# Loading x + h eight sub-blocks at a time in the last stage of a graph kernel, with packed tables

## The edit

Every turn loads x + h of eight consecutive node blocks, beginning at the node block of the turn's first sub-block, in one transfer of 512 KB, one turn ahead, into a ring of four such groups. Beside the ring stands a block of zeros. TensorE reads from a new table, four numbers of six bits to a word, which place of the ring (or the zeros) a sub-block takes, and the identity product goes first. SyncE's chunk numbers and ScalarE's destinations stand two to a word. The tables have 8 in place of 7 columns, and setup builds and writes the new ones.

```diff
-COLS = -(-SPANS // P)
+COLS = SL
+HELD = 4 * SL
+assert SPANS <= P * COLS
...
-            act.dma_start(xh_tab[NS * P:NS * P + P, :], wide[:, 0:P]).then_inc(tables_out, 16)
+            act.dma_start(xh_tab[NS * P:(NS + SL) * P, :].rearrange("(t p) f -> p t f", p=P),
+                          wide[:, 0:SL * P].rearrange("p (t f) -> p t f", f=P)).then_inc(tables_out, 16)
             act.wait_ge(tables_done, 1)
             act.nop(nofuse=True)
-            for k, frm in enumerate((sp_i[:, 1, :], sp_i[:, 2, :], sp_f[:, 7, :].bitcast(I32))):
-                act.dma_start(tabs[k, :].rearrange("(p c) -> p c", p=P), frm).then_inc(tables_out, 16)
-            act.dma_start(pwords.rearrange("(p c) -> p c", p=P), pr_i[:, 1, 0:1]).then_inc(tables_out, 16)
-            act.dma_start(pkeeps.rearrange("(p c) -> p c", p=P), pr_f[:, 3, :]).then_inc(tables_out, 16)
-            act.wait_ge(tables_out, 96)
+            tables = (("stab", sp_i[:, 1, 0:COLS // 2]), ("sdst", sp_i[:, 2, 0:COLS // 2]), ("sslot", sp_i[:, 5, 0:COLS // 4]),
+                      ("sblock", sp_i[:, 5, COLS // 4:COLS // 4 + 1]), ("skeep", sp_f[:, 7, :].bitcast(I32)),
+                      ("ptab", pr_i[:, 1, 0:1]), ("pkeep", pr_f[:, 3, :].bitcast(I32)))
+            for name, frm in tables:
+                act.dma_start(tabs[name].rearrange("(p c) -> p c", p=P), frm).then_inc(tables_out, 16)
+            act.wait_ge(tables_out, 16 + 16 * len(tables))
             act.nop(nofuse=True)
-            act.dma_start(g["ptab"][0:1, :], pwords.rearrange("(a n) -> a n", a=1)).then_inc(tables_out, 16)
-            act.dma_start(g["pkeep"][:, :], pkeeps.partition_broadcast(P)).then_inc(tables_out, 16)
-            act.dma_start(g["stab"][0:1, :], tabs[0:1, :]).then_inc(tables_out, 16)
-            act.dma_start(g["sdst"][0:1, :], tabs[1:2, :]).then_inc(tables_out, 16)
-            act.dma_start(g["skeep"][:, :].bitcast(I32), tabs[2, :].partition_broadcast(P)).then_inc(tables_out, 16)
-            act.wait_ge(tables_out, 176)
+            for name, frm in tables:
+                if name in ("skeep", "pkeep"):
+                    act.dma_start(g[name][:, :].bitcast(I32), tabs[name].partition_broadcast(P)).then_inc(tables_out, 16)
+                else:
+                    act.dma_start(g[name][0:1, :], tabs[name].rearrange("(a n) -> a n", a=1)).then_inc(tables_out, 16)
+            act.wait_ge(tables_out, 16 + 32 * len(tables))
...
+            step(v.scalar_tensor_tensor(sp_i[:, 1, 0:COLS // 2], sp_f[:, 9, 1:COLS:2], 2048.0, sp_f[:, 9, 0:COLS:2], ALU.mult, ALU.add))
+            step(v.tensor_scalar(sp_i[:, 5, :], sp_i[:, 0, :], HELD - SL, None, ALU.bitwise_and))
+            step(v.scalar_tensor_tensor(sp_f[:, 10, :], own, own[:, 0:1], sp_i[:, 5, :], ALU.subtract, ALU.add))
+            step(v.scalar_tensor_tensor(sp_f[:, 10, :], sp_f[:, 10, :], float(-HELD), sp_f[:, 8, :], ALU.add, ALU.mult))
+            step(v.tensor_scalar(sp_f[:, 10, :], sp_f[:, 10, :], float(HELD), None, ALU.add))
+            for i in range(3):
+                half = sp_f[:, 10, 3:COLS:4] if i == 0 else sp_f[:, 11, 0:COLS // 4]
+                step(v.scalar_tensor_tensor(sp_f[:, 11, 0:COLS // 4], half, 64.0, sp_f[:, 10, 2 - i:COLS:4], ALU.mult, ALU.add))
+            v.tensor_copy(sp_i[:, 5, 0:COLS // 4], sp_f[:, 11, 0:COLS // 4])
+            step(v.tensor_copy(sp_i[:, 5, COLS // 4:COLS // 4 + 1], own[:, 0:1]))
...
+            step(v.tensor_tensor(sp_f[:, 10, :], sp_f[:, 8, :], sp_f[:, 9, :], ALU.add))
+            v.scalar_tensor_tensor(sp_i[:, 2, 0:COLS // 2], sp_f[:, 10, 1:COLS:2], 1024.0, sp_f[:, 10, 0:COLS:2],
+                                   ALU.mult, ALU.add).then_inc(tables_done, 1)
...
-        xh = q.sb("sp_xh", [P, SL, P])
+        xh = q.sb("sp_xh", [P, 2 * HELD, P])
...
+            def load_own(k):
+                block_at = sp.value_load(g["sblock"][0:1, bass.ds(k, 1)], min_val=0, max_val=NS)
+                sp.wait_ge(xh_in, k * 16)
+                sp.nop(nofuse=True)
+                sp.dma_start(xh[:, bass.ds((k % 4) * SL, SL), :],
+                             xh_tab[bass.ds(block_at * P, SL * P), :].rearrange("(t p) f -> p t f", p=P)).then_inc(xh_in, 16)
+
             def body(k, first):
-                for j in range(SL):
-                    word = sp.value_load(g["stab"][0:1, bass.ds(k * SL + j, 1)], min_val=0, max_val=(TMAX - 1) * 512)
-                    chunk = sp.snap(word >> 9)
-                    row = sp.snap(word & 511)
-                    if not first:
-                        sp.wait_ge(added, k * SL + (j + 1 - SL))
-                        sp.nop(nofuse=True)
-                    sp.dma_start(meta[:, j, :], he_v[:, bass.ds(chunk, 1), META:META + 4].rearrange("p a f -> p (a f)")).then_inc(span_in[j], 16)
-                    sp.dma_start(xh[:, j, :], xh_tab[bass.ds(row * P, P), :]).then_inc(span_in[j], 16)
+                if first:
+                    sp.dma_start(xh[:, 0:SL, :], xh_tab[0:SL * P, :].rearrange("(t p) f -> p t f", p=P)).then_inc(xh_in, 16)
+                for j in range(0, SL, 2):
+                    word = sp.value_load(g["stab"][0:1, bass.ds(k * (SL // 2) + j // 2, 1)], min_val=0, max_val=TMAX * 2048 - 1)
+                    for i in range(2):
+                        chunk = nc.s_assert_within(sp.snap(word >> 11 if i else word & 2047), 0, TMAX - 1)
+                        if not first:
+                            sp.wait_ge(added, k * SL + (j + i + 1 - SL))
+                            sp.nop(nofuse=True)
+                        sp.dma_start(meta[:, j + i, :], he_v[:, bass.ds(chunk, 1), META:META + 4].rearrange("p a f -> p (a f)")).then_inc(span_in[j + i], 16)
+                    if j == 0:
+                        load_own(k + 1)
 
             all_turns(sp, body)
...
-                    pool.wait_ge(span_in[j], k * 32 + 32)
+                    pool.wait_ge(span_in[j], k * 16 + 16)
...
+            v.memset(xh[:, HELD, :], 0.0)
...
+                    if j % 4 == 0:
+                        word = pe.value_load(g["sslot"][0:1, bass.ds(k * (SL // 4) + j // 4, 1)], min_val=0, max_val=(1 << 24) - 1)
+                    slot = pe.snap((word >> (6 * (j % 4))) & (2 * HELD - 1))
                     if not first or j >= BANKS:
                         pe.wait_ge(added, s + 1 - BANKS)
+                    if j == 0:
+                        pe.wait_ge(xh_in, k * 16 + 16)
                     pe.wait_ge(marked, s + 1)
                     pe.wait_ge(nbr_in[j], k * 16 + 16)
-                    pe.wait_ge(span_in[j], k * 32 + 32)
-                    nc.tensor.matmul(bank(j), oh[:, j, :], nbr[:, j, :], start=True, stop=False)
-                    nc.tensor.matmul(bank(j), g["ident"][:, :], xh[:, j, :], start=False, stop=True).then_inc(summed, 1)
+                    nc.tensor.matmul(bank(j), g["ident"][:, :], xh[:, bass.ds(slot, 1), :].rearrange("p a f -> p (a f)"), start=True, stop=False)
+                    nc.tensor.matmul(bank(j), oh[:, j, :], nbr[:, j, :], start=False, stop=True).then_inc(summed, 1)
...
-                for j in range(SL):
-                    at = act.value_load(g["sdst"][0:1, bass.ds(k * SL + j, 1)], min_val=0, max_val=rows - 1)
-                    act.wait_ge(added, k * SL + (j + 1))
-                    if not first or j >= PUTS:
-                        act.wait_ge(put[j % PUTS], k * (SL // PUTS * 16) + (j // PUTS + 1) * 16)
-                    act.nop(nofuse=True)
-                    act.dma_start(to[bass.ds(at * P, P), :], acc[:, j, :]).then_inc(put[j % PUTS], 16)
-
-            body(0, True, out, SPLIT + SL - 1 + SL)
+                for j in range(0, SL, 2):
+                    word = act.value_load(g["sdst"][0:1, bass.ds(k * (SL // 2) + j // 2, 1)], min_val=0, max_val=(1 << 20) - 1)
+                    for i in range(j, j + 2):
+                        at = nc.s_assert_within(act.snap(word >> 10 if i > j else word & 1023), 0, rows - 1)
+                        act.wait_ge(added, k * SL + (i + 1))
+                        if not first or i >= PUTS:
+                            act.wait_ge(put[i % PUTS], k * (SL // PUTS * 16) + (i // PUTS + 1) * 16)
+                        act.nop(nofuse=True)
+                        act.dma_start(to[bass.ds(at * P, P), :], acc[:, i, :]).then_inc(put[i % PUTS], 16)
```

More of the change, by code:

```diff
@@ L66, in sem, with setup_phase @@
         return self.ctx.enter_context(self.nc.semaphore(name))
-def setup_phase(nc, w, g, he, xh_tab, tabs, pwords, pkeeps):
+def setup_phase(nc, w, g, he, xh_tab, tabs):
     with ExitStack() as ctx:
@@ L91, in setup_phase @@
         pr_f, pr_i = q.sb("pr_f", [P, 7, PAIRS]), q.sb("pr_i", [P, 2, PAIRS], I32)
-        sp_f = q.sb("sp_f", [P, 11, COLS])
+        sp_f = q.sb("sp_f", [P, 12, COLS])
         ccol = q.sb("ccol", [P, 2])
-        sp_i = q.sb("sp_i", [P, 5, COLS], I32)
+        sp_i = q.sb("sp_i", [P, 6, COLS], I32)
         off, off_i = q.sb("off", [P, 2, 2]), q.sb("off_i", [P, 3, 2], I32)
@@ L418, in _ @@
```

(34 more changed lines are left out.)

## The computation

```python
def _L1_gnn_ref(x, src_idx, dst_idx):
    x_j = x[src_idx]
    agg = jax.ops.segment_sum(x_j, dst_idx, num_segments=x.shape[0])
    return x + agg
...
h = jnp.maximum(_layernorm(x, axis=-1), 0.0)
x = x + _L0_gnn_ref(h, edge_index_t, edge_attr_64, 50000, ...)
h = jnp.maximum(_layernorm(x, axis=-1), 0.0)
x = x + _L1_gnn_ref(h, src, dst)
```

## Where the time went without the edit

| what | before |
|---|---|
| time, median of 3 runs | 6207.55 us (6206.82 to 6213.82) |
| the profiled execution's own time | 6201.98 us |
| its span | 6200.2 us |
| busy over the span: PE, DVE, POOL | 76%, 59%, 56% |
| last stage, from about 5060 us: busy PE, POOL, DVE in 5500 to 6000 us | 297.03, 234.04, 157.29 us |
| granted TensorE clock in 5500 to 6000 us | 0.50 |
| DMA share and rate there | 0.40, 99 GB/s |
| setup: the last VectorE table steps; DMA traffic of the clearing of the edge records | about 275 us; to about 350 us |

### One profiled run, no edit

One profiled execution on the slowest core, in us unless ns is written; L12 is line 12 of the kernel. 1 busy time (PEld: TensorE's weight loads), 2 busy tenths in 40 slices (PEclk: granted clock), 3 DMA queues, 4 the chain that ended last, 5 costly groups with the idle time before them and its releaser, 6 DMA issues. The chain is left out here.

```text
span 6200.2 us, 144549 instructions
## 1 busy us (share of the span) xinstructions
PE 4721.9 (76%) x27401; PEld 3561.2 (57%) x27401; DVE 3639.6 (59%) x11363; ACT 2215.8 (36%) x6147; POOL 3470.2 (56%) x3449
## 2 busy tenths in 40 slices
PE   8459999999997999999998888888980015555555
PEld 2124444444445888888887888888870014444444
DVE  8746776666664666666655556555658863333332
ACT  0034444444443555555554444444444420000000
POOL 0035655555655777777776777777760014444444
PEclk9766666666667999999999999999995555555555
DMA  9954444444444888887876778766668864334434
GB/s 390 412 194 143 141 140 142 141 134 143 142 138 152 231 232 231 231 235 232 236 231 177 183 179 182 183 182 181 185 166 247 250 186 99 99 99 99 99 99 100
DMA packets 1276110, 1126.05 MB, mean 182 GB/s; under 512 B 209066, under 2 KB 1200146, under 8 KB 1267732
## 3 DMA queue, kind: packets, MB, share of 16 engines
q1 hardware_dynamic: 965240, 756.76, 39.6%
q0 software_dynamic: 122112, 277.60, 17.5%
q10 hardware_dynamic: 188716, 91.25, 5.3%
HBM read 580.71 MB, written 545.38 MB: 182 GB/s over the span
## 5 line engine op out<-in xcount | busy, mean ns | idle before, releaser
L856 POOL DMA_INDIRECT l_nbr<-t,l_rec x2080 | 2016.7, 970 | 666.6 <-issue 574.8
L1229 POOL DMA_INDIRECT sp_nbr<-h_tab,sp_meta x560 | 527.9, 943 | 1035.4 <-DMA sp_xh<-xh_tab 633.7
L1285 PE MATMUL sp_ps<-sp_nbr,sp_oh 128*128 128x128 f32 x1120 | 429.7, 487 | 886.2 <-DMA sp_nbr<-h_tab,sp_meta 512.4
L700 POOL DMA_INDIRECT he<-rec_d,pos x392 | 464.2, 1184 | 897.2 <-ACT rec_d L585 791.8
L1285 PEld LDWEIGHTS sp_ps<-sp_nbr,sp_oh 128*128 128x128 f32 x1120 | 279.8, 310 | 1035.7 <-issue 878.1
L878 DVE TENSOR_TENSOR l_nbr<-l_nbr,l_rec 128x256 f32<-128x256 f32 x1040 | 437.8, 421 | 630.4 <-DMA l_nbr<-t,l_rec 629.0
L942 PE MATMUL l_s_ps<-l_oh,l_msg 128*128 128x128 f32 x4160 | 656.6, 281 | 90.1 <-ACT l_msg L998 86.3
L932 PE MATMUL l_pre_ps<-l_own,l_oht 128*128 128x128 f32 x4160 | 696.1, 290 | 4.5 <-DMA l_own<-t 4.5
L998 ACT ACTIVATE l_msg<-l_pre 128x256 f32<-128x256 f32 x1040 | 434.2, 417 | 585.5 <-DVE l_pre L887 559.4
L942 PEld LDWEIGHTS l_s_ps<-l_oh,l_msg 128*128 128x128 f32 x4160 | 551.5, 193 | 119.5 <-ACT l_msg L998 115.1
L887 DVE TENSOR_TENSOR l_pre<-l_pre_ps,l_nbr 128x256 f32<-128x256 f32 x1040 | 436.4, 420 | 273.4 <-PE l_pre_ps L932 255.1
(11 more groups left out here) (239 smaller groups left out, 9382.4 us busy)
## 6 DMA issues: line engine op xcount, KB each, us to landing
l_rec<-he SPq DMA_DIRECT2D x520, 264.0 KB
he<-wide SPq DMA_DIRECT2D x65, 2080.0 KB, 47.9
l_own<-t SPq DMA_DIRECT2D x1040, 128.0 KB
t<-l_res SPq DMA_DIRECT2D x520, 192.0 KB
t<-t_sb SPq DMA_DIRECT2D x98, 768.0 KB, 4.1
sp_xh<-xh_tab SPq DMA_DIRECT2D x560, 64.0 KB
out<-sp_acc ACTq DMA_DIRECT2D x544, 64.0 KB
l_nbr<-t,l_rec POOLq DMA_INDIRECT x2080
```

The lines of the kernel that those rows point to most:

```text
L700: pool.indirect_dma_start(he[:, :], bass.IndirectOffsetOnAxis(ap=pos[s][:, t:t + 1], axis=0), rec_d[s][:, t, :], None).then_inc(sd_out[s], 16)
L856: pool.indirect_dma_start(nbr[:, c, :], None, t_in[0:NP, :].rearrange("r (a f) -> (r a) f", f=P), bass.IndirectOffsetOnAxis(ap=rec[:, c, m ...
L1229: pool.indirect_dma_start(nbr[:, j, :], None, h_tab[:, :], bass.IndirectOffsetOnAxis(ap=meta[:, j, 3:4].bitcast(I32), axis=0)).then_inc(nb ...
L1285: nc.tensor.matmul(bank(j), oh[:, j, :], nbr[:, j, :], start=True, stop=False)
```

## Measured

The kernel now needs 4.7% less time.

| what | before | after |
|---|---|---|
| time, median of 4 runs each | 6210.68 us (6206.82 to 6217.71) | 5916.94 us (5896.34 to 5926.95) |
| ratio, with its 95% interval | | 0.9529 (0.9513 to 0.9545) |
| the profiled execution's own time; its span | 6201.98; 6200.2 us | 5926.95; 5925.2 us |
| first load of the last stage to the end of the span | 5062.53 to 6200.2: 1137.7 us | 5081.80 to 5925.2: 843.4 us |
| one turn of eight sub-blocks on SyncE's queue | 16.02 us in the earlier trace rows, 16.07 us on average over the stage | 11.81 us on average |

The kernel is 294 us, 4.7%, faster, and the gain comes from the last stage, which is 294.3 us shorter in the profiles. It begins 19.3 us later, so the two profiled executions, one of before that lies under its four timed runs and the highest of after, lie 275.0 us apart.

The account below looks back on a forecast made before the run. SyncE's queue paced the last stage; afterwards TensorE (1.54 us a sub-block) and GpSimd (1.51 us) would limit it. Turns of 13.4 or 15.4 us save 183 or 43 us; the middle, 110 us, gives 6097 us (5990 to 6190).

Parts of the forecast that it names:

- SyncE's queue sets the pace before the change: Last stage: SyncE's word read, record load and x + h load take 1.94 us a sub-block, 16.02 us a turn; TensorE waits.
- The x + h loads leave the queue: SyncE's queue, last stage: seven of eight x + h loads go, about 0.58 us a sub-block; about 1.3 us a turn returns.
- Half the word reads leave it: SyncE's queue, last stage: halving the word reads takes away about 0.35 us a sub-block.
- SyncE then needs about 1.2 us a sub-block: Last stage after the change: SyncE needs about 1.2 us a sub-block, so it no longer sets the pace.
- The next limits stand close behind: Last stage: TensorE's passes and gap take 1.54 us a sub-block, GpSimd's gather with its gap 1.51 us.
- TensorE's register work may add 0.3 us a sub-block: Last stage, TensorE's word read, shift, mask and address: hidden, a turn takes 13.4 us; adding 0.3 us a sub-block, 15.4 us.
- the story of a slower kernel: TensorE's sequencer already busy for 1.54 us; words cost 0.5 us a sub-block more, 17.3 us a turn, 6297 us; slower 0.11.
- the middle: Saving of 110 us, taken between 183 us (TensorE's register work hidden) and 43 us (0.3 us added to each sub-block).
- Setup's extra steps cost nothing: Setup: the extra steps on VectorE end long before the clearing of the edge records does, and cost nothing.

## Review

### Why the prediction had the direction and not the size

The forecast was 6097 us (5990 to 6190); 5916.94 us were measured, a gain of 294 us in place of 110. The main cause of the gain is that SyncE has less to do in each turn of the last stage. A turn of eight sub-blocks fell from 16.07 to 11.81 us on average, and 70 turns of 4.26 us make 298 us, against 294 us measured. SyncE fills that turn with its own work: in the last stage of the kernel before no wait of its queue over 0.15 us is listed, and in the changed kernel waits of 19.3 us in all, 0.28 us a turn. It is instructions on that queue that count, not bytes and not landing: the bytes of x + h are the same; with one 2 KB load more for each sub-block the changed kernel took 6178.94 us, 262 us back; and the kernel before, with its gather freed from waiting for x + h, took 6206.71 us, against 6211.42 us for the kernel before beside it.

Point by point:

- *SyncE's queue sets the pace before the change.* Right: it has no listed wait there, and freeing the gather changed nothing.
- *The x + h loads leave the queue: 0.58 us a sub-block, less 1.3 us a turn for the large load, 234 us in all.* Right within about 5%. With the large loads alone, words unpacked, the kernel took 5989.41 us, 222 us less than before.
- *Half the word reads leave it: 0.35 us a sub-block, 196 us in all.* Too much: packing brought 72 us. In the changed trace a record that needs no word of its own starts 0.87 us after the last record, one that reads a packed word 1.53 us after. With one number to a word each comes about 1.37 us after the last, so a plain read costs 0.50 us. A pair saves 2 x 1.37 - 2.40 = 0.34 us, 0.17 us a sub-block or 95 us in all: a packed word is dearer to read and unpack than a plain one. In its place stand SyncE's new waits for places, 19.3 us in all, which make up most of the difference between 95 and 72 us.
- *SyncE then needs about 1.2 us a sub-block and no longer sets the pace.* Too low, and wrong in the main. Records do come at 1.20 us on average, but the large load with its number read adds 1.46 + 1.65 - 1.53 = 1.58 us a turn, and the loop's end 0.3 to 0.4 us. That makes about 11.5 us of SyncE's own work a turn. With TensorE relieved of its slot words the turn was 11.57 us, 0.09 of them waits for a place to come free; the changed kernel's 11.81 us hold 0.28 us of such waits. So SyncE still sets all but about 0.3 us of the turn, and the loop round gather, TensorE and VectorE, through which the chain of waits runs, is just behind it. With the four word reads a turn that packing had removed put back, the turn was 12.78 us, and no wait for a place over 0.15 us was left.
- *The next limits stand close behind: TensorE at 1.54 us a sub-block, GpSimd at 1.51 us, so a turn of at least 13.4 us.* This is the step that failed. It took gaps that followed SyncE's pace for the engines' own. With TensorE's register work at nothing this cap alone gives 6024 us, 108 us above the measured 5916.94. After the change sub-blocks on TensorE follow each other in as little as 0.85 us and gathers in 1.25 us, and the turn is 11.81 us. The trace of before had shown it already, in a stretch where work had piled up. GpSimd there:

```profile
5508.61 0.94 POOL L1229 DMA_INDIRECT sp_nbr<-h_tab,sp_meta  x1 [0.30 <-issue]
5509.86 0.95 POOL L1229 DMA_INDIRECT sp_nbr<-h_tab,sp_meta  x1 [0.31 <-issue]
5511.11 0.95 POOL L1229 DMA_INDIRECT sp_nbr<-h_tab,sp_meta  x1 [0.30 <-issue]
```

and TensorE, with two passes to a line and the other two passes left out:

```profile
5510.17 0.77 PE L1285 MATMUL sp_ps<-sp_nbr,sp_oh 128*128 128x128 f32 x2 [3.30 <-issue]
...
5511.29 0.76 PE L1285 MATMUL sp_ps<-sp_nbr,sp_oh 128*128 128x128 f32 x2
...
5512.43 0.76 PE L1285 MATMUL sp_ps<-sp_nbr,sp_oh 128*128 128x128 f32 x2
```

Gathers 1.25 us apart with 0.30 us between, sub-blocks 1.12 and 1.14 us apart. Eight gathers at 1.25 us are 10.0 us a turn, below what SyncE needs, and eight sub-blocks at 1.14 us are 9.1 us, so the cap of 13.4 us was never there.

- *TensorE's register work may add 0.3 us a sub-block.* Wrong. Without slot words and computed addresses the kernel took 5893.78 us, about 23 us less than with them (ratios to before of 0.9459 to 0.9505 against 0.9513 to 0.9545), or 0.04 us a sub-block. What more it takes is hidden. The forecast of 6097 us stood on half of it being paid, and the story of a slower kernel (6297 us) on more than that. The sum slips here too: 0.3 us on each of eight sub-blocks makes 13.4 + 2.4 = 15.8 us and 15 us saved, not 15.4 and 43; the middle would then have been about 6108 us, further off.
- *Setup's extra steps cost nothing.* Not quite. VectorE's steps still end early, but the change also writes seven tables in place of five, and the wait for them grew. Timeline before: first table write, first table read, first load of the next stage:

```profile
275.68 1.54 ACTq L194 DMA_DIRECT2D tabs<-sp_i  x2
...
311.98 0.24 ACTq L199 DMA_DIRECT2D ptab<-pwords  x1
...
360.63 0.40 SPq L510 DMA_DIRECT2D x<-in_x  x1
```

and after:

```profile
279.51 0.35 ACTq L200 DMA_DIRECT2D tab_stab<-sp_i  x1
...
330.76 0.24 ACTq L207 DMA_DIRECT2D stab<-tab_stab  x1
...
367.89 0.40 SPq L522 DMA_DIRECT2D x<-in_x  x1
```

From the first table write to the first read it took 36.3 us and now 51.3 us, and the next stage began 7.3 us later. The three other kernels with the new tables began it at 369.65 to 370.43 us, the one with the old tables and a freed gather at 360.00 us, so the new setup cost 7 to 10 us. Why the wait for the tables grew was not tried. What else makes the last stage begin 19.3 us later in this profile is not settled; the other runs with the new tables began it at 5078 to 5081 us, and the kernel with the old ones and a freed gather at 5068 us.

So two errors worked against each other: SyncE's own arithmetic, taken alone, would have promised a turn of 8 x (1.94 - 0.58 - 0.35) + 1.3 and 0.5 for the loop, 9.9 us, where its own work measured about 11.5 us; and a false cap made it 13.4 to 15.4 us. The 11.81 us lay between. Without the cap the forecast would have been about 5779 us and missed on the other side.

The Trainium skill, in "Perfetto Trace Analysis", section "What 'DMA-bound' means", knows a kernel bound by the issuing engine's sequencer by a track that is solid DMA slices, and names large descriptors as what matters. This case agrees that the issuing engine can be the limit, but not on how it looks: in a sub-block of 1.94 us the two DMA slices were 0.66 us, the rest a word read, register work and the time between instructions. Nor did the rows grow that a load moves: those of x + h are 512 bytes in both; fewer instructions did it.

### What to carry to other kernels

Count what a queue's engine executes for each tile, word reads, unpacking, waits and addresses with the DMA issues, before looking at bytes. Read an engine's own limit where its work has piled up, from its shortest spacing there; a gap that nothing explains is no floor while another engine sets the pace. Price the unpacking too: here two numbers to a word saved 0.34 us a pair, where one word read costs 0.50 us.

### What the runs showed of the hardware

A load of 2 KB landed 3.53 us after its issue at 5558.85 us, 2.54 us behind a 512 KB load on the same queue; one issued at 5542.18 us, 2.37 us ahead of the next 512 KB load, landed in 1.77 us (both by the chain of waits after the change). Two loads are no rule, but the median gather, too, took 3.7 us to land in the changed kernel and 2.7 us in the kernel before with its gather freed. As SyncE's own work fills all but 0.28 us of a turn, little of either shows in the time.

TensorE's mean granted clock in the last stage went from 0.50, the level of 1.2 GHz throughout, to 0.60, so part of the stage ran at 2.4 GHz. Ahead of one such stretch its passes had followed each other almost without a gap: from 5518 to 5522 us it was busy for 3.99 of 4 us at a granted clock of 0.50, and from 5522 to 5524 us the clock was 0.99. What the higher level is worth was not tried; SyncE's work accounts for the gain without it.
